# A state-space layer rebuilt: rotation from PSUM, bias and norm through rank-2 products, angle sums on TensorE

## The diff under test

The block `ssm_gates` is merged into `ssm_heads`. The norm's root is no longer divided out of B and C: the bias is multiplied with the root by a product of two rows, added in PSUM to the projection, and the reciprocal roots are applied to x (with the gates) and to y. VectorE multiplies the sums in PSUM with the norm's weight and cosine or sine, eight passes of 128 x 512 per step, and GpSimd adds or subtracts them. Even and odd parts stay apart, so that each score is a sum of two products over 64 rows. The angles' running sum is a product with a triangle of ones. The decay scan covers 4 x 256 columns, and the block of later queries with earlier keys is a product of its own. Projections run one step ahead. The projection of keys and values of the next layer moves into the last rounds.

```diff
-        def project_angles(pe, k, b):
-            ...
-        def sums_of_squares(pe, k, g):
-            ...
-            nc.tensor.matmul(c.bank[:, 4 + g, :], halves[:], sq[:, 2 * g, :], start=True, stop=True
-                             ).then_inc(s[("ssq_b", "ssq_c")[g]], 1)
+        def angles(pe, k):
...
+            for t in range(NT):
+                for j in range(KD):
+                    last = nc.tensor.matmul(c.bank[:, 4, T * t:T * (t + 1)], c.x_t[:, j, P * t:P * (t + 1)],
+                                            w_th[k % 2][:, j].rearrange("p b n -> p (b n)"),
+                                            start=j == 0, stop=j == KD - 1)
+        def sum_angles(pe, k):
+            pe.wait_ge(s["ang_done"], k + 1)
+            for b in range(2):
+                nc.tensor.matmul(c.bank[:, 4, T * b:T * (b + 1)], ang[:, 0, b, :], tri[:], start=b == 0, stop=False)
+                last = nc.tensor.matmul(c.bank[:, 4, T * b + P:T * (b + 1)], ang[:, 1, b, :], tri[:, 0:P],
+                                        start=False, stop=b == 1)
+        def sums_of_squares(pe, k, g):
+            for half in range(2):
+                pe.wait_ge(s[sqs], 2 * k + half + 1)
+                last = nc.tensor.matmul(c.bank[64 * g:64 * g + 64, 5, :], sel[:], sq[:, 2 * g + half, :],
+                                        start=half == 0, stop=half == 1)
+        def add_bias(pe, k, g):
+            pe.wait_ge(s[rooted], k + 1)
+            for half in range(2):
+                at = 64 * g + 32 * half
+                for b in range(2):
+                    last = nc.tensor.matmul(c.bank[:, 2 * g + half, T * b:T * (b + 1)], bw[at:at + 2, 2 * k + b, :],
+                                            root[at:at + 2, T * b:T * (b + 1)], start=False, stop=True,
+                                            skip_group_check=True)
+        def turn_roots(pe, k):
+            for b in range(2):
+                for t in range(NT):
+                    out = c.bank[:, 7, RT0:RT0 + 16].rearrange("p (g t b h) -> p g t b h", g=2, t=NT, b=2)[:, :, t, b]
+                    last = nc.tensor.matmul(out, root[:, T * b + P * t:T * b + P * (t + 1)],
+                                            pick[:].rearrange("p (g h) -> p g h", g=2), start=True, stop=True)
+        def scores(pe, k, b):
+            for blk in range(NT):
+                t0 = T * b + P * blk
+                for par in range(2):
+                    for h in range(2):
+                        rows = slice(64 * h, 64 * h + 64)
+                        last = nc.tensor.matmul(c.bank[:, S_BANK + h, T * blk:T * blk + T - P * blk],
+                                                rot[rows, k % 2, 0, par, t0:t0 + P],
+                                                rot[rows, k % 2, 1, par, t0:T * (b + 1)],
+                                                start=par == 0, stop=par == 1)
+        def outputs(pe, k, b):
+            for h in range(2):
+                u = 2 * b + h
+                for blk in range(NT):
+                    nc.tensor.matmul(y[:, blk], mix[:, u, blk, :], xs[:, blk, u, :], start=True, stop=True)
+                last = nc.tensor.matmul(y[:, 2], off[:, u, :], xo[:, u, :], start=True, stop=True)
         @block.tensor
...
+            for i in range(STEPS + 1):
+                if now and i:
+                    project(pe, i, 0)
+                if has(i + 1):
+                    angles(pe, i + 1)
+                if now:
+                    sums_of_squares(pe, i, 0)
+                if has(i + 1):
+                    sum_angles(pe, i + 1)
+                if back:
+                    scores(pe, i - 1, 0)
+                if now:
+                    add_bias(pe, i, 0)
+                    project(pe, i, 1)
+                if back:
+                    outputs(pe, i - 1, 0)
+                    scores(pe, i - 1, 1)
+                if now:
+                    sums_of_squares(pe, i, 1)
+                if back:
+                    outputs(pe, i - 1, 1)
+                if now:
+                    add_bias(pe, i, 1)
+                    turn_roots(pe, i)
+        def take_root(act, k, g):
+            nc.scalar.activation(root[rows, :], c.bank[rows, 5, :], ACT.Sqrt, bias=eps[rows, 0:1])
+        def keep_off(act, k, b):
+            nc.scalar.activation(off[:, 2 * b:2 * b + 2, :], c.bank[:, S_BANK:S_BANK + 2, P:2 * P], ACT.Copy)
         @block.scalar
...
+            for i in range(STEPS + 1):
+                now, back = has(i), has(i - 1)
+                if now and i:
+                    squares(act, i, 0)
+                if now:
+                    take_root(act, i, 0)
+                if has(i + 1):
+                    whole_turns(act, i + 1)
+                if not now:
                     output.silu(act)
+                if back:
+                    keep_off(act, i - 1, 0)
+                if now:
+                    squares(act, i, 1)
+                else:
+                    keys.keep_values(act, 0)
+                if has(i + 1):
+                    sines(act, i + 1)
+                if back:
+                    keep_off(act, i - 1, 1)
+                if now:
+                    take_root(act, i, 1)
+                else:
+                    keys.keep_values(act, 1)
-        def norm(dve, g, k):
-        def add_squares(dve, k, g):
-        def rotate(dve, k):
-        def later_starts(dve, k):
+        def weigh(dve, k, b):
+            nc.vector.tensor_tensor(mix[:, 2 * b:2 * b + 2],
+                                    c.bank[:, S_BANK:S_BANK + 2, :].rearrange("p h (c t) -> p h c t", t=P)[:, :, 0:3:2],
+                                    dec[:, :, 2 * b:2 * b + 2, :].rearrange("p c h t -> p h c t"), ALU.mult)
+        def decays(dve, k):
+            dve.wait_ge(s["al_loaded"], 32 * k + 32)
+            if k:
+                dve.wait_ge(s["weighed"], 2 * k)
+            nc.vector.tensor_tensor_scan(dec[:].rearrange("p c u t -> p (c u t)"), alphas[:].rearrange("p c u t -> p (c u t)"),
+                                         eye[:].rearrange("p c t -> p (c t)"), 0.0, ALU.mult, ALU.add
+                                         ).then_inc(s["scan_done"], 1)
+            dve.wait_ge(s["scan_done"], k + 1)
+            if k:
+                dve.wait_ge(s["xs_done"], 2 * k)
+            nc.vector.tensor_copy(dend[:], dec[:, 0, :, P - 1]).then_inc(s["ends_done"], 1)
+            dve.wait_ge(s["ends_done"], k + 1)
+            if k == 0:
+                dve.wait_ge(s["tok_kept"], 2)
+            nc.vector.copy_predicated(dec[:], eye_i[:].unsqueeze(1).unsqueeze(1).broadcast_to([P, NT, 4, P]),
+                                      tok[:, 4:6, 4 * k:4 * k + 4].unsqueeze(3).broadcast_to([P, NT, 4, P])
+                                      ).then_inc(s["dec_done"], 1)
+        def products(dve, k, g):
+            for n, (half, angle) in enumerate(((0, cs), (1, sn), (0, sn), (1, cs))):
+                if n < 2:
+                    dve.wait_ge(s[biased], 2 * k + half + 1)
+                nc.vector.scalar_tensor_tensor(pr[:, g, n, :], c.bank[:, 2 * g + half, :],
+                                               norm_w[:, 2 * g + half:2 * g + half + 1], angle[:, k % 2, :],
+                                               ALU.mult, ALU.mult).then_inc(s[done], 1)
         @block.vector
...
+            for i in range(STEPS + 1):
+                now, back = has(i), has(i - 1)
+                if has(i + 1):
+                    turn_rates(dve, i + 1)
                 if back:
+                    scale_sources(dve, i - 1)
+                    weigh(dve, i - 1, 0)
+                if has(i + 1):
+                    fractions(dve, i + 1)
+                if now:
+                    products(dve, i, 0)
+                if not now:
+                    keys.keep_keys(dve)
                 if back:
+                    weigh(dve, i - 1, 1)
+                if now:
+                    decays(dve, i)
                 if back:
+                    keep_outputs(dve, i - 1)
+                if now:
+                    products(dve, i, 1)
-        def rotate_pool(pool, k):
+        def rotate(pool, k, g):
+            for par, op in enumerate((ALU.subtract, ALU.add)):
+                nc.gpsimd.tensor_tensor(rot[:, k % 2, g, par, :], pr[:, g, 2 * par, :], pr[:, g, 2 * par + 1, :], op)
```

More of the change, by code:

```diff
@@ L220, in ssm @@
         output.end(start_loads, output_loads)
[L223 to L337, removed]
@@ L445, in sb @@
         return c.sbuf(name, shape, dt, ctx=own)
-    bias = sb("bc_bias", [P, PAIRS, 4])
-    norm_w = sb("bc_norm_w", [P, 4])
-    halves = sb("halves", [P, P])
-    above = sb("above", [P, P + 1])
-    diag = sb("diag", [P, P + 1])
-    above_i = sb("above_i", [P, P + 1], I32)
+    w_th = [sb(f"w_th{e}", [P, KD, 2, P]) for e in range(2)]
+    w_b = [sb(f"w_b{e}", [P, 2, KD, 2, P]) for e in range(2)]
+    w_c = [sb(f"w_c{e}", [P, 2, KD, 2, P]) for e in range(2)]
+    rot = sb("rot", [P, 2, 2, 2, SEG])
```

(272 more changed lines are left out.)

534 lines of the change are left out of this document (233 added, 301 removed).

## The computation

```python
xp, z = x @ Wx.T, x @ Wz.T
Bm = rmsnorm((x @ WB.T).reshape(B_, L, H, N), Bn_w) + B_bias
Cm = rmsnorm((x @ WC.T).reshape(B_, L, H, N), Cn_w) + C_bias
dt, lam = softplus(x @ Wdt.T), sigmoid(x @ Wlam.T)
theta_cumsum = jnp.cumsum((x @ Wth.T).reshape(B_, L, H, N // 2) * dt[..., None], axis=1)
Bm, Cm = rope(Bm, theta_cumsum), rope(Cm, theta_cumsum)
alpha = jnp.exp(dt * -jnp.exp(A_log))
beta, gamma = (1.0 - lam) * dt * alpha, lam * dt
def step(carry, inputs):
    h, B_prev, x_prev = carry
    Bt, Ct, xt, at, bt, gt = inputs
    h = at * h + bt * outer(B_prev, x_prev) + gt * outer(Bt, xt)
    return ((h, Bt, xt), Ct @ h)
y = lax.scan(step, ...) * silu(z)
return y @ Wout.T
```

## The kernel as it stood

| | |
|---|---|
| median of 3 runs | 1170.19 us |
| profiled execution, span of the slowest core | 1169.2 us (cores 1156.9 to 1169.2) |
| TensorE matmul busy | 891.0 us (76%) x4538 |
| VectorE busy | 785.5 us (67%) x1187 |
| ScalarE busy | 534.5 us (46%) x896 |
| GpSimd busy | 514.1 us (44%) x358 |
| from 52 to 520 us: TensorE, VectorE, ScalarE, GpSimd | 304.2, 419.1, 227.0, 360.6 us of 468 |
| granted TensorE clock from 52 to 520 us | 0.78 |

### Its profile

How to read it: one execution, slowest core, us unless ns; L and a number is a source line. 1 busy time by engine, 2 the same in 40 slices (tenths; PEclk the granted TensorE clock), 3 DMA queues, 4 the chain that set the end, 5 groups by cost and what they waited for, 6 DMA issues and landing times. The chain is left out here.

```text
span 1169.2 us, 12932 instructions; the slowest of 8 cores (1156.9 to 1169.2 us)
## 1 busy us (share of the span) xinstructions
PE 891.0 (76%) x4538; PEld 725.1 (62%) x4538; DVE 785.5 (67%) x1187; ACT 534.5 (46%) x896; POOL 514.1 (44%) x358
## 2 busy tenths in 40 slices
PE   5666676666676667576978668999999999985986
PEld 3445455455555555455747447888788888873865
DVE  1799988889989989862624676667676584422332
ACT  3664545455554445511422754454464452432752
POOL 0489777777777777762202132232322322200260
PEclk8877877778878868667988988989999897975898
DMA  6412334422222220004000231011010000001300
GB/s 178 156 43 100 111 100 152 124 81 81 81 82 81 81 82 27 27 27 167 1 1 1 108 109 73 1 73 37 1 37 1 1 1 1 1 1 40 113 1 10
DMA packets 19264, 69.90 MB, mean 60 GB/s; under 512 B 4032, under 2 KB 10496, under 8 KB 15616
## 3 DMA queue, kind: packets, MB, share of 16 engines
q1 hardware_dynamic: 19200, 69.07, 17.8%
HBM read 68.64 MB, written 0.43 MB: 59 GB/s over the span
## 5 line engine op out<-in xcount | busy, mean ns | idle before, releaser
L2176 POOL TENSOR_TENSOR k_kqp<-k_kqp,k_e 128x256 f32<-128x256 f32 x112 | 82.3, 755 | 272.2 <-PE bank L1755 272.2
L552 PE MATMUL bank<-sq,halves 128*128 128x512 f32 x64 | 55.3, 968 | 129.7 <-DVE sq L751 129.6
L538 PE MATMUL bank<-x_t,w_step 128*128 128x256 f32 x512 | 121.1, 392 | 4.3 <-DVE nbc L745 4.3
L888 POOL TENSOR_TENSOR rot<-pr 64x512 f32<-64x512 f32 x32 | 114.4, 3574 | 5.0 <-DVE pr L764 2.8
L538 PEld LDWEIGHTS bank<-x_t,w_step 128*128 128x128 f32 x512 | 98.4, 197 | 18.1 <-DVE nbc L745 5.1
L883 POOL TENSOR_TENSOR rot<-pool_products 64x512 f32<-64x512 f32 x64 | 105.1, 1642 | 5.0
L552 PEld LDWEIGHTS bank<-sq,halves 128*128 128x128 f32 x64 | 16.1, 305 | 137.7 <-issue 137.7
L878 POOL TENSOR_TENSOR pool_products<-nbc,sn 128x512 f32<-128x512 f32 x32 | 46.6, 1458 | 109.2 <-ACT nbc L655 88.9
L643 ACT ACTIVATE rms<-bank,ssm_eps 128x512 f32<-128x512 f32 x32 | 22.0, 687 | 140.6 <-PE bank L552 140.6
L1755 PE MATMUL bank<-k_kqp,k_kq 128*128 128x128 f32 x448 | 67.9, 298 | 23.9 <-DVE k_kq L2073 15.6
L1755 PEld LDWEIGHTS bank<-k_kqp,k_kq 128*128 128x128 f32 x448 | 62.4, 208 | 36.4 <-DVE k_kq L2073 18.5
(11 more groups left out here) (314 smaller groups left out, 2339.1 us busy)
## 6 DMA issues: line engine op xcount, KB each, us to landing
w_step<-in_ssm_step SPq DMA_DIRECT2D x16, 1280.0 KB, 9.2
alphas<-ssm_alpha_rows SPq DMA_DIRECT2D x16, 768.0 KB, 4.8
kda_qkv<-in_kda_qkv SPq DMA_DIRECT2D x8, 768.0 KB, 4.5
dts<-ssm_dt_rows SPq DMA_DIRECT2D x32, 128.0 KB, 7.9
kda_fg<-in_kda_fg SPq DMA_DIRECT2D x9, 256.0 KB, 5.3
arena<-in_xm_q SPq DMA_DIRECT2D x2, 1024.0 KB, 9.0
arena<-in_xm_o SPq DMA_DIRECT2D x1, 2048.0 KB, 12.9
had_in<-in_had_in SPq DMA_DIRECT2D x1, 2048.0 KB, 10.1
```

What stands on the lines that cost most here:

```text
L538: last = nc.tensor.matmul(c.bank[:, 2 * g + half, T * b:T * (b + 1)], w_step[k % 2][:, b, j, 1 + 2 * g + half, :], c.x_t[:, j, :], start=j ...
L552: nc.tensor.matmul(c.bank[:, 4 + g, :], halves[:], sq[:, 2 * g, :], start=True, stop=True).then_inc(s[("ssq_b", "ssq_c")[g]], 1)
L888: nc.gpsimd.tensor_tensor(rot[0:64, k % 3, 1, g, :], pr[64:128, 2 * g, :], pr[64:128, 2 * g + 1, :], ALU.subtract).then_inc(s["rot_p"], 1)
L2176: last = nc.gpsimd.tensor_tensor(right, right, factor.broadcast_to([P, g, m]), ALU.mult)
```

## On the chip

Change in run time: -6.4%.

The changed kernel takes 1097.03 us (median of 4 runs) against 1169.7 us beside it: ratio 0.9364, 95% interval 0.9338 to 0.939, 73 us less. The profiled execution has a span of 1089.6 us (cores 1080.1 to 1089.6). In some runs of most kernels a pair of cores or a whole die ran at a lower clock, so ratios leave those runs out and steps are read on other cores. A step here is the distance between the first and the last of the 16 decay scans, divided by 15. "Round" stands for the same period as TensorE sees it.

The account below looks back on a forecast made before the run. TensorE was to become the bound: 25.7 us of work plus some 0.8 of waiting per step, 26.5. Fifteen periods saving 3.4 us each (51) and some 5 at start and end gave about 1114; predicted 1112 us, range 1070 to 1150.

Parts of the forecast that it names:

- The main cause: State-space step: VectorE sets the pace at 30 us before; afterwards TensorE becomes the bound at 26.5 us.
- The 15 periods: Periods between the 16 state-space steps: each saves 3.4 us, 51 us in all.
- VectorE's relief: State-space step on VectorE: eight products reading PSUM take 6 us, several passes go, about 15 us per step is left.
- TensorE's sum: TensorE's work per state-space step: 25.7 us, with some 0.8 us of waiting 26.5.
- The scores: Score matmuls per step on TensorE: doubled to 5.9 us, but partly overlapping on separate row halves, so 4.4 us.
- The bias: Bias matmuls per step on TensorE: 8 of the 28 passes priced at 0.45 us each.
- The full clock: TensorE in the state-space stage: having fewer gaps, it should hold nearly its full clock.
- The forecast wait: TensorE's waiting for the last root in each state-space step: some 0.8 us.
- Start and end: Before and after the steps: dt's trip through memory goes, bias preparation comes; together some 5 us saved.

## Afterwards

### Why the prediction was right, and where its steps missed

**The main cause, shown.** Before, VectorE set the pace of the state-space layer, a step of 29.75 us for four heads: it was busy 110 of 120 us, and its decay scan shortened alone, by 1.07 us, took 2.1 us off the step. The change brings VectorE to some 13 us per step (193 of 388 us busy), and TensorE, busy 386.2 of 388 us, now sets a step of 26.0 us. A second decay scan of 2.29 us per step on VectorE left the step at 26.0 us, and two matmuls of 1.86 us together taken from TensorE brought it to 25.15. The 15 periods between 16 steps give 15 x 3.75 = 56 us of the 79.6 that the two profiles differ by. The first scores are ready 20.9 us earlier, the last round is 6.6 us shorter beyond that, and the way from the last scores to the end took 4.0 back. The medians differ by 73 us; the profiled execution of the changed kernel was its fastest, at 1091.6 us against the median of 1097.03.

**VectorE's relief: right.** It was forecast that eight products from PSUM take 0.74 us each in place of four at 1.7 us beside GpSimd and the norm's four; they take 0.74, and none of the 128 took more than 0.76. VectorE was put at 15 us per step and has 13. In the kernel before, the products between two SBUF tiles had a median of 1.74 us and a minimum of 0.69:

```profile
L764 DVE TENSOR_TENSOR pr<-nbc,cs x32: 692/1743/1757, 47.2 to 500.8; 128x512 f32<-128x512 f32 x32
```

The Trainium skill (Advanced Engine Details and Errata, VectorE Performance Modes) says that VectorE's second SBUF port is shared with GpSimd, so that GpSimd's instructions and VectorE's two-port ones block each other. The traces show such a slowdown beside GpSimd (0.69 to 1.74 us), though not through which port it comes. With one operand in PSUM it is gone: a product at 235.5 us of the changed kernel took 0.74 us while GpSimd added from 235.0 to 237.6. GpSimd is also busy less, 77 of 388 us against 361 of 468 before.

**TensorE's sum: too high by 3 us at full clock.** Forecast was 25.7 us of work and 0.8 of waiting. With the dips of the clock gone by another order of the same products the step was 23.4 us, and 23.05 on the core with a clock of 1.00. Two terms were mis-sized. The scores (products over 64 rows, neighbours on the upper and the lower half in turn) were put at 4.4 us and take 2 x 1.51 = 3.0: neighbours on separate row halves overlap more than was read from the attention layer's four passes in 0.70 us. Ordered so that neighbours share a half they took 2 x 2.47 us. The bias was put at 3.6 us, at the price of full-height matmuls, and takes 2 x 1.07 = 2.1. Its products are two rows high and two of the four lie in another row group; that this is why they are cheap was not tested. The Trainium skill (TensorEngine Tiling (Array Packing), Key Properties) says that different tiles can load weights and multiply in parallel; for the scores the two orders bear it out (1.51 against 2.47 us).

**The full clock: wrong.** It was forecast that TensorE, having fewer gaps, holds nearly its full clock. It has almost no gaps (0.12 us a step) and yet a mean granted clock of 0.90: behind each round's outputs of 8 columns, two-row bias and roots of 4 columns the clock falls to half, 1.2 GHz, and the projection that follows takes up to 6.3 us instead of 3.7. Reordering alone, with the roots moved and a wide projection set between outputs and bias, brought the clock to 0.99, the step from 26.0 to 23.4 us and the kernel to 1058.86 us (0.8899 of the kernel before). So the 2.6 us per step were the clock, but for the 0.12 us of waiting.

The narrow stretch is the part of the cause that the runs show: with the roots alone moved out of it the clock fell in 7 of 14 rounds, with the wide projection in its middle in none up to 370 us, and again in the last rounds, which have no such projection left. The short wait in front of the bias does not suffice for a fall (it stood in all 14 of those rounds) and is not needed for one (the kernel with the scores in the other order had no gap at all and a clock of 0.93); whether it adds to the falls stays open, as the best order removed it too.

This error and the one in TensorE's sum have opposite signs and cancel almost exactly. That the step came out as forecast (26.0 against 26.5 us) is luck. The Trainium skill (TensorE: Matmul & The Clock Gate, What's actually happening) says that the throttled state is the default and activity releases it. In this trace the clock stands at 1.00 or 0.50, with values between them only in a microsecond in which it changes, and it falls with TensorE busy 0.87 us or more of every microsecond.

**The forecast wait: nearly hidden.** 0.8 us were forecast for TensorE's wait for the last root; 0.12 us a step are left. With two matmuls left out it shows, 0.49 us beside 0.42 for ScalarE's copy of a block of the scores, so that 1.86 us less of TensorE's work gave only 0.85.

**Start and end: too small.** Some 5 us were forecast, and 20.9 + 6.6 - 4.0 = 23.5 came. Two things bring the first scores forward in the traces: the first rotation products start at 40.5 instead of 47.3 us (6.8), and from there to the first weighing it takes 24.8 instead of 38.9 us (14.1), and in that time the kernel before runs a whole further round of VectorE's products (68.2 to 74.9 us) ahead of its first scores. No run took this apart. That is 18 us more than forecast, where the 15 periods gave 5 more (56 against 51); it is the largest part of why 1097.03 us came and not 1112.

### What to carry to other kernels

When work moves to an engine that will then set the pace, write out its sum again at the prices of its own rows, with two checks: which neighbours sit on separate row groups, and where the narrow products stand together. A busy TensorE is no sign of a full clock; spread narrow or low products between wide ones before looking for fewer of them. Look at the depth of a software pipeline as a cost at its start: with less running ahead the first scores came 14 us sooner after the first rotation here, though no run tested the depth alone.

### What the hardware showed that was not expected

- The granted clock fell to 0.50 with TensorE busy 0.87 to 1.00 of every microsecond, behind some 3.5 us of products of 4 and 8 columns and of two rows, in each of 14 rounds. With 1 us less of them in a row the stage's clock was 0.95, and cut in two by 1.8 us of wide passes 0.99.
- It fell also with TensorE busy 380.00 of 380 us, to a mean of 0.93.
- Products of two rows and 256 columns took 1.07 us for 8 passes, where 8 passes of full height took 1.8.
- Two predicated copies on VectorE took 1.36 us together with GpSimd idle and 3.42 us beside its products; a shorter decay scan alone, in the same kernel, brought their means from 1.79 and 1.43 us to 1.26 and 1.01.
